# A decoder's attention loop: scores and values of two head pairs issued together

### Which function is being tuned?

```python
b, n, h, dh, nn = 16, 256, 16, 64, 2
q = (xn @ Wq).reshape(b, n, h, dh).transpose(0, 2, 1, 3)
k, v = jnp.split(x @ Wkv, 2, axis=-1)        # both to heads as q
k = jnp.concatenate([null_k, k], axis=2)
v = jnp.concatenate([null_v, v], axis=2)
q = _l2norm(q) * q_scale
k = _l2norm(k) * k_scale
sim = jnp.einsum('bhid,bhjd->bhij', q, k) * 8.0 + slopes * bias
sim = jnp.where(causal, -max, sim)
attn = jax.nn.softmax(sim, axis=-1)
out = jnp.einsum('bhij,bhjd->bhid', attn, v)
return out.transpose(0, 2, 1, 3).reshape(b, n, h * dh) @ Wout
```

### What does the change do?

In even steps PE does the scores of pairs g and g+1 one after the other, and in odd steps none. In odd steps it does the values of pairs g-4 and g-3 together, and in even steps none. DVE takes both score pairs in the even step, ahead of its copies to pT and its reciprocals. ScalarE reads two halves of the values' tile in even steps. The exponentials, the division, the transposes and the output projection keep one pair a step. The probability tile has slots for four pairs in place of three, pT for three in place of two; to make room, three tiles of the setup lie on top of tiles that are used later. The bank planner's guesses of how long a bank is held are other ones.

```diff
@@ -1169,9 +1169,7 @@
         b1 = [K["b1"], sb("b1_perturbed", [P, FC])]
         b2_col3 = sb("b2_perturbed_cols", [P, 3])
         wr = sb("router", [P, NE0])
-        bias_rows = sb("bias_rows", [3, 3 * D + NE0])
         bias_parts = sb("bias_parts", [P, 3 * D + NE0], BF16)
-        bias_work = sb("bias_work", [3, 2, 3 * D + NE0])
         pick = sb("l2_part_pick", [3, 3])
         ones = sb("l2_ones", [P, P], BF16)
         iota_p = sb("l2_iota_p", [P, 1], I32)
@@ -1190,7 +1188,6 @@
         null_v2 = sb("null_v2", [32, 2, DH1])
         null_ss = sb("null_ss", [32, 2])
         null_blk = sb("null_blk", [P, PAIRS1, 2, NULLS])
-        null_vblk = sb("null_vblk", [P, PAIRS1 * 36])
         null_out = sb("null_out", [P, D])
         w_null = sb("w_null", [P, H1, NULLS])
         dist = sb("dist", [P, N])
@@ -1243,7 +1240,7 @@
         rq = sb("rq", [P, NT, H1])
         nneg = sets(2, "nneg", [P, NT, H1, NULLS])
         nmin = sets(2, "nmin", [P, NT, H1])
-        NPR = 6
+        NPR = 8
 
         probs = sb("probs1", [P, NPR, 2 * (N + NULLS)])
         mag, tier = probs[:, 0, 0:F], probs[:, 1, 0:F]
@@ -1258,7 +1255,8 @@
         low = sb("low", [P, NPR, 2])
         sums = sb("sums1", [P, NPR, 2])
         rsums = sb("rsums1", [P, NPR, 2])
-        pT = sb("pT1", [P, 4, 3, P])
+        PTS = 6
+        pT = sb("pT1", [P, PTS, 3, P])
         pn = sets(2, "pn", [P, NT, H1, NULLS])
         pnT = sb("pnT", [P, N])
         w_qk = sb("w_qk", [P, H2, D])
@@ -1274,6 +1272,9 @@
         wq2T = p2T[:, 0:2].rearrange("p c (a n) -> p (c a) n", n=P)
         wk2T = p2T[:, 2:4].rearrange("p c (a n) -> p (c a) n", n=P)
         wv2T = s2n[:, 0].rearrange("p h k -> p (h k)").rearrange("p (c n) -> p c n", n=P)
+        bias_rows = s2n[0:3, 0].rearrange("p h k -> p (h k)")[:, 0:3 * D + NE0]
+        bias_work = p2T[0:3].rearrange("p c n -> p (c n)")[:, 0:2 * (3 * D + NE0)].rearrange("p (a n) -> p a n", a=2)
+        null_vblk = keys2[:, 0].rearrange("p h k -> p (h k)")[:, 0:PAIRS1 * 36]
 
         banks = [ctx.enter_context(nc.psum_tensor(f"pq{i}", [P, 512], F32)) for i in range(6)]
         o_ps = ctx.enter_context(nc.psum_tensor("pr_heads", [P, 2, N], F32))
@@ -1614,13 +1615,13 @@
                                        start=False, stop=(p == PAIRS2 - 1), skip_group_check=True)
                 mm.then_inc(ring.filled("y2", u), 1)
 
-            def scores(u, p):
+            def scores(u, p, held):
                 if p == 0:
                     for t in range(NT):
                         for j in range(2):
                             ring.wait_read(pe, "kT", u, t, j)
                             ring.wait_read(pe, "qT", u, t, j)
-                ps = [ring.open(pe, "s1", u, p, 0, held=0.5), ring.open(pe, "s1", u, p, 1, held=0.5, beside=("s1", u, p, 0))]
+                ps = [ring.open(pe, "s1", u, p, 0, held=held), ring.open(pe, "s1", u, p, 1, held=held, beside=("s1", u, p, 0))]
                 for t in range(NT):
                     w = (t + 1) * P
                     for i in range(2):
@@ -1635,7 +1636,7 @@
                 a = 2 * n % NPR
                 pe.wait_ge(*p_ready.at(2 * (n + 1)))
                 for i in range(2):
-                    ps = ring.open(pe, "p1T", u, p, i, held=0.5)
+                    ps = ring.open(pe, "p1T", u, p, i, held=0.5 if p % 2 else 0.75)
                     pe.transpose(ps[:, 0:P], probs[:, a, keys(i, P)], ident[:])
                     first_key = keys(i, N).start
                     for kt in range(2):
@@ -1649,14 +1650,15 @@
                     for t in range(NT):
                         for j in range(2):
                             ring.wait_read(pe, "v", u, t, j)
-                if n:
-                    pe.wait_ge(*o1_read.at(n))
+                unread = n - 1 if n % 2 == 0 else n
+                if unread > 0:
+                    pe.wait_ge(*o1_read.at(unread))
                 for i in range(2):
                     ring.wait_read(pe, "p1T", u, p, i)
                 for kt in range(2):
                     for i in range(2):
                         h = 2 * p + i
-                        b = (2 * n + i) % 4
+                        b = (2 * n + i) % PTS
                         tgt = o_ps[64 * i:64 * i + 64, n % 2]
                         if kt == 0:
                             pe.matmul(tgt[:, 0:N], v1[u][:, 0, h * DH1:(h + 1) * DH1],
@@ -1691,8 +1693,9 @@
             def first_step(g):
                 if PAIRS1 * U + 6 <= g < PAIRS1 * U + 22:
                     hold_late(g)
-                if g < PAIRS1 * U:
-                    scores(*divmod(g, PAIRS1))
+                if g % 2 == 0 and g < PAIRS1 * U:
+                    scores(*divmod(g, PAIRS1), 0.4)
+                    scores(*divmod(g + 1, PAIRS1), 0.6)
                 if 2 <= g < PAIRS1 * U + 2:
                     probs_T(*divmod(g - 2, PAIRS1))
 
@@ -1701,8 +1704,10 @@
                     heads_out(g - 5)
                 if (g - 17) % PAIRS1 == 0 and 0 <= g - 17 < PAIRS1 * U:
                     v2((g - 17) // PAIRS1)
-                if 3 <= g < PAIRS1 * U + 3:
-                    values(g - 3)
+                if g % 2:
+                    for n in (g - 4, g - 3):
+                        if 0 <= n < PAIRS1 * U:
+                            values(n)
 
             steps = dict(xT=x_T, hT=h_T, logits=router, up0=lambda u: up(u, 0), up1=lambda u: up(u, 1),
                          down0=lambda u: down(u, 0), down1=lambda u: down(u, 1), x1T=x1_T, null=null,
@@ -1893,12 +1898,12 @@
             def first_step(g):
                 if (g - 18) % PAIRS1 == 0 and 0 <= g - 18 < PAIRS1 * U:
                     v2((g - 18) // PAIRS1)
-                n = g - 4
-                if 0 <= n < PAIRS1 * U:
-                    act.wait_ge(*o1_full.at(n + 1))
-                    if n >= 4:
-                        act.wait_ge(*o1_used.at(n - 3))
-                    act.activation(o1T[:, n % 4, :], o_ps[:, n % 2], ACT.Copy).then_inc(o1_read.sem, 1)
+                for n in (g - 5, g - 4):
+                    if g % 2 == 0 and 0 <= n < PAIRS1 * U:
+                        act.wait_ge(*o1_full.at(min(g - 3, PAIRS1 * U)))
+                        if n >= 4:
+                            act.wait_ge(*o1_used.at(n - 3))
+                        act.activation(o1T[:, n % 4, :], o_ps[:, n % 2], ACT.Copy).then_inc(o1_read.sem, 1)
 
             def last_step(g):
                 u, p = divmod(g, PAIRS1)
@@ -1940,7 +1945,7 @@
             chain.add(dve.memset(bias_parts[:], 0.0))
             dve.memset(null_out[:], 0.0)
             dve.memset(pnT[:], 0.0)
-            dve.memset(null_vblk[:], 0.0)
+            dve.memset(null_vblk, 0.0)
             dve.memset(null_blk[:], 0.0).then_inc(cleared, 1)
             thr = K["thr"][:].bitcast(F32)
 
@@ -2157,11 +2162,11 @@
                 moments(u, 3, r3)
 
             def first_step(g):
-                u, p = divmod(g, PAIRS1)
-                if u < U:
-                    a = 2 * g % NPR
-                    if 2 * g >= NPR:
-                        m = g - NPR // 2
+                for n in (g, g + 1) if g % 2 == 0 and g < PAIRS1 * U else ():
+                    u, p = divmod(n, PAIRS1)
+                    a = 2 * n % NPR
+                    if 2 * n >= NPR:
+                        m = n - NPR // 2
                         ring.wait(dve, "p1T", m // PAIRS1, m % PAIRS1, 1)
                         dve.wait_ge(*pn_ready.at(m + 1))
                     dve.tensor_copy(probs[:, a:a + NT, N:N + 2 * NULLS].rearrange("q t (h n) -> q t h n", n=NULLS),
@@ -2177,11 +2182,11 @@
                         ins.then_inc(ring.read("s1", u, p, i), 1)
                 if 2 <= g < PAIRS1 * U + 2:
                     m = g - 2
-                    if m >= 2:
-                        dve.wait_ge(*o1_full.at(m - 1))
+                    if m >= PTS // 2:
+                        dve.wait_ge(*o1_full.at(m + 1 - PTS // 2))
                     for i in range(2):
                         ps = ring.wait(dve, "p1T", m // PAIRS1, m % PAIRS1, i)
-                        dve.tensor_copy(pT[:, (2 * m + i) % 4].rearrange("k t q -> k (t q)"), ps[:, 0:3 * P])\
+                        dve.tensor_copy(pT[:, (2 * m + i) % PTS].rearrange("k t q -> k (t q)"), ps[:, 0:3 * P])\
                             .then_inc(ring.read("p1T", m // PAIRS1, m % PAIRS1, i), 1)
                 if 1 <= g < PAIRS1 * U + 1:
                     a = 2 * (g - 1) % NPR
```

### What does the profiler show before the change?

One profiled execution on the slowest core, in us unless ns is written; L12 is line 12 of the kernel. 1 busy time (PEld: TensorE's weight loads), 2 busy tenths in 40 slices (PEclk: granted clock), 3 DMA queues, 4 the chain that ended last, 5 costly groups with the idle time before them and its releaser, 6 DMA issues. The chain is left out here.

```text
span 1864.3 us, 43667 instructions
## 1 busy us (share of the span) xinstructions
PE 1639.4 (88%) x15584; PEld 1268.3 (68%) x15584; DVE 1326.0 (71%) x4587; ACT 1140.5 (61%) x2772; POOL 1044.9 (56%) x1598
## 2 busy tenths in 40 slices
PE   7999899997999999999999999999878999499920
PEld 4566666666877777777777777776656777389920
DVE  6788888755678888888888888997647884601127
ACT  2566666553788887777787877776314775144412
POOL 4477777653345665656566666666431433175275
PEclk8999999999999999999999999999879999699965
DMA  4111111102000000000000000000013320355222
GB/s 101 50 49 55 56 55 56 52 8 84 18 1 2 1 7 6 4 7 9 7 9 7 9 4 5 5 4 6 7 59 105 94 85 19 102 76 78 57 65 85
DMA packets 80222, 70.23 MB, mean 38 GB/s; under 512 B 16000, under 2 KB 67082, under 8 KB 79882
## 3 DMA queue, kind: packets, MB, share of 16 engines
q1 hardware_dynamic: 74730, 56.33, 9.9%
q0 software_dynamic: 4608, 9.45, 3.6%
q10 hardware_dynamic: 672, 1.67, 0.2%
HBM read 26.52 MB, written 13.63 MB: 22 GB/s over the span
## 5 line engine op out<-in xcount | busy, mean ns | idle before, releaser
L2293 POOL TENSOR_SCALAR probs<-probs,rsums 128x128 f32<-128x128 f32 (+1 forms) x512 | 208.6, 426 | 295.1 <-DVE rsums L2190 294.4
L1056 POOL TENSOR_SCALAR at_least<-magnitudes,candidates 128x512 bf16<-128x512 f32 x128 | 198.7, 1567 | 99.2 <-DVE candidates L941 99.2
L1911 ACT ACTIVATE probs<-probs,low 128x130 f32<-128x130 f32 (+1 forms) x512 | 227.7, 460 | 6.3 <-DVE low L2174 6.2
L2174 DVE CUSTOM_DVE_ANT_0 probs<-dist,pq,nmin 128x128 f32<-128x128 f32 (+1 forms) x512 | 181.4, 410 | 67.9 <-PE pq L1627 67.9
L1013 DVE TENSOR_REDUCE negmax<-ps_scores 128x4 f32<-128x1024 f32 x128 | 156.2, 1220 | 52.6 <-PE ps_scores L632 51.6
L810 ACT ACTIVATE pT<-ps_scoresT 128x1024 f32<-128x1024 f32 x128 | 131.1, 1024 | 79.7 <-PE ps_scoresT L640 75.7
L2184 DVE COPY pT<-pq 128x384 f32<-128x384 f32 x256 | 130.2, 550 | 3.9 <-PE pq L1642 3.9
L1822 ACT ACTIVATE qn<-pq 128x512 f32<-128x512 f32 x128 | 77.2, 603 | 72.2 <-PE pq L1484 70.5
L3315 POOL DMA_INDIRECT m_x<-token_rows,m_idx_put x80 | 75.7, 947 | 79.6 <-DVE m_idx_put L3245 33.1
L1627 PE MATMUL pq<-k1T,q1T 64*128 64x128 f32 (+1 forms) x1024 | 119.3, 352 | 0.5 <-ACT k1T L1837 0.4
L3267 DVE COPY m_y<-pm 128x256 f32<-128x256 f32 x40 | 17.0, 425 | 139.5 <-PE pm L3153 139.5
(11 more groups left out here) (546 smaller groups left out, 5104.6 us busy)
## 6 DMA issues: line engine op xcount, KB each, us to landing
qkT<-qk_parts SPq DMA_DIRECT2D x48, 256.0 KB, 2.6
cqT<-cq_parts SPq DMA_DIRECT2D x24, 256.0 KB, 2.5
expert_answers<-m_y SPq DMA_DIRECT2D x40, 128.0 KB, 2.0
m_w<-in_L_ffn_moe_w_dram SPq DMA_DIRECT2D x16, 256.0 KB, 5.7
ckT<-ck_parts SPq DMA_DIRECT2D x24, 128.0 KB, 2.6
x<-in_x_dram SPq DMA_DIRECT2D x16, 128.0 KB, 2.2
qkT<-no_max_rows SPq DMA_DIRECT2D x16, 128.0 KB, 2.6
x_mid<-x SPq DMA_DIRECT2D x16, 128.0 KB, 1.8
```

Source lines behind the costliest of these rows:

```text
L1056: pool.tensor_scalar(at_least[:, a, :], mags[:, 512 * (a // 2):512 * (a // 2) + 512], cf[:, a:a + 1], None, ALU.is_ge).then_inc(mask_ready ...
L1911: ins = act.activation(probs[:, a, keys_nulls(i, w)], probs[:, a, keys_nulls(i, w)], ACT.Exp, bias=low[:, a, i:i + 1], scale=-1.0, accum_o ...
L2174: ins = dve.tensor_tensor_reduce(probs[:, a + t, keys(i, w)], dist[:, (1 - t) * P:N], ps[:, t * P:t * P + w], slopes[h], nmin[u][:, t, h:h ...
L2293: ins = pool.tensor_scalar(probs[:, a + t, keys(i, w)], probs[:, a + t, keys(i, w)], rsums[:, a + t, i:i + 1], 1.0, ALU.mult, ALU.mult)
```

### What were the times without the change?

| | |
|---|---|
| time, median of 3 runs | 1867.13 us (1865.39 to 1868.11) |
| profiled execution | 1866.03 us, span 1864.3 us |
| PE busy | 1639.4 us (88%) |
| DVE busy | 1326.0 us (71%) |
| ScalarE (ACT) busy | 1140.5 us (61%) |
| GpSimd (POOL) busy | 1044.9 us (56%) |
| from 700 to 800 us: PE, DVE, ACT, POOL busy | 97.92, 85.36, 78.38, 61.58 us |
| granted PE clock from 700 to 1200 us | 1.00 |

### What was predicted before the run?

The prediction took the matmul engine (PE), 98% busy in the middle of the second loop, as the bound: 1867 - 32 for borders + 26 for late probabilities, less a little that the waits hide, gave 1860 us, range 1837 to 1884.

### What happened to the run time?

Change in run time: +4.1%.

The changed kernel takes 1943.98 us (median; 1934.69 to 1950.55), the kernel before 1867.56 us (1861.97 to 1869.24) on the same chip: a ratio of 1.0408, 95% interval 1.0386 to 1.0430. The forecast was 1860 us, 1837 to 1884.

A forecast was written before the change was run, and what follows sets the result against it.

The forecast's parts named there:

- the engine that bounds it: Middle of the second loop: PE is busy 98% of the time at full clock, so any wait of PE lengthens the kernel.
- the borders saved: Second loop: borders between kinds of matmul paid every second step, about 0.5 us saved per two steps, 64 times, 32 us.
- the border into the values: PE, second loop: change of matmul kind before the values, put at 0.05 to 0.1 us.
- late probabilities: Odd steps' opening transposes: PE waits about 1 us after light even steps, one or two in four; 16 times 1.6 us, 26 us.
- The slack of 1.7 to 2.4 us: Kernel before: scores stand ahead of the transposes of the probabilities and leave them 1.7 to 2.4 us to spare.
- a little more: PSUM banks: four of six taken by scores cost a little more, with no number given.
- partly inside the same waits: PSUM banks: part of the small bank cost falls within PE's waits for the second pair's probabilities.

### Why was the prediction wrong?

**Main cause.** The matmul engine (PE) was the bound, and the change made it wait for what the paired scores had moved. Two score pairs in a row delay the vector engine's reciprocals, so the probabilities of the second pair come late. And their scores take four of the six PSUM banks in one burst, a rhythm for which the planner, which fixes at build time the bank of each result, often chose a bank still being read while another was free. Over the second loop PE idled 103.2 us, 27.0 before: waits for the probabilities went from 3.2 to 35.2 us, waits at banks, by the planner's list held against the trace, from 6.2 to 47.6 us. With nothing changed but the reciprocals, done between the two score pairs instead of behind them, the kernel went from 1943.98 to 1902.77 us (41 back). With nothing changed but which bank each result takes it ran in 1912.97 us (31 back). With both it ran in 1872.76 us, 71 of the 76 us back. Of the banks' 31 us about 20 came in with the change, as the same rule for the banks made the kernel before 11 us faster, too.

**Right: the engine that bounds it.** PE was taken as the bound, so that its waits count in full. Of the 82 us by which the profiled execution is longer, 76 are idle time of PE in the loop. Its busy time in all stayed (1639.4 and 1643.3 us), as two things pull against each other: the saved borders take time out of it, and a lower clock (granted 0.97 in the loop, 0.99 before) makes the same matmuls longer. With the reciprocals early PE was busy 807.6 us in the loop, against 823.0 before and 831.8 in the changed kernel.

**Right: the borders saved.** About 0.5 us in two steps, 32 us in all, was forecast for borders between kinds of matmul met half as often. The starts of the matmuls give 4.40 us before and 3.94 us after for the same work of two steps: 0.46 us, 29 us in all. The forecast also put the border into the values at 0.05 to 0.1 us; no run shows that one by itself, and the 0.46 us hold it. The Trainium skill, TensorEngine Tiling (Array Packing), section Key Properties, says that changing the tiling mode drains the engine, while another tile in the same mode doesn't. The trace agrees: before, PE's weight loads stood 0.33 us on average between scores of 64 rows and full transposes, 74 times over 512 us, and after the change 36 times.

**Wrong in size and place: late probabilities.** The mechanism was forecast: the second pair's probabilities come 6.6 us behind the first score matmul, because its own shift stands ahead of the reciprocals, and the odd step opens with their transposes. The trace shows 6.6 us (1362.61 to 1369.2). In the middle the size was about right, too: waits of about 1 us in one or two of four even steps were forecast, and waits of 1.0 us in one of four were measured, 2.1 us in 16 steps. But the forecast took the whole loop for the middle and arrived at 26 us. At the beginning and the end of the loop steps have few other stages and are shorter than the chain. In the last 14 steps the changed kernel took 14.1 us more than before, and 0.7 us less with the reciprocals early; in the first 16 it was 9.9 and then 3.7 us. In all it was 41 us. The waits were also the occasion for a lower clock, which the forecast didn't have. A part of the lateness comes from the paired values: they take 0.8 us out of the even step, in which this chain runs. With values back to one pair a step the kernel took 1914.37 us, 30 less, and the wait for the probabilities fell from 9.3 to 2.4 us in 512 us. The slack of 1.7 to 2.4 us that the forecast gave the kernel before was a middle value: between the end of GpSimd's division and the transposes its trace has 0.5 to 3.6 us in steps 16 to 64.

**Wrong: the step that failed most, "a little more" for banks.** Four of six banks with scores were put at next to nothing, as partly inside the same waits. They cost 31 us, 20 of them new. "Partly inside the same waits" holds for the middle only, where banks and early reciprocals alone gave back 27 and 10 us and together 31; over the whole kernel they add up (31 + 41 against 71 together). Nor was it plain shortage. In 8 steps of the middle PE idled 3.7 us at banks, 2.3 us of it while another bank was free. At 921.78 us it had waited 0.93 us for a bank whose reader, ScalarE, was in the middle of four feed-forward activations, and a bank with scores had been free for all of that time. The planner's order comes from guesses of how long a bank is held, and the new rhythm made them wrong more often. The right banks brought 16 steps of the middle from between 114.7 and 117.6 us to 109.1 or 109.2 us, with 107.2 before. A rule that costs 11 us at an even rhythm costs 31 at one in bursts.

**Where the saved borders went.** With both waits mended the kernel is still 5 us slower than before, and 16 us slower than the kernel before with the same bank rule, though it saves 29 us of borders. So by estimate (16 + 29) some 45 us of other cost stand in it, and no experiment shows what they are. The traces say only where they stand: in the loop PE idles 55.2 us, against 21.9 us in the kernel before with the same bank rule, and the granted clock is 0.98 against 1.00. Waits of another kind have grown in turn: PE's for the normalised context went from 6.7 us before to 13.9 us between 520 and 1300 us (3.7 us in the kernel before with the bank rule), and a wait of 6.9 us for a bank that ScalarE reads is there. What each of them is worth was not tried. With the values in twos and the scores single the kernel ran in 1875.34 us, 8 over before: the borders of the values didn't pay even alone.

### What carries over to other kernels?

Where one engine is the bound and works in order, putting like work together saves its borders but makes bursts: count what stands behind the burst on the other engines, put what is waited for (here the reciprocals) ahead of its second half, and redo any plan of buffers made for the old rhythm. Price a latency chain against the shortest steps, those of the filling and the draining of the pipeline above all, not against the mean step of the middle. When an engine waits for a buffer, look whether another one was free at that moment: wrong choice and shortage look the same in a list of waits. And try each remedy on the old kernel, too: a part of what it gives back may not have come in with the change.

### What did the runs show of the hardware?

Two short waits in a row were followed by a stretch at the lower clock, in a loop where PE is 90% busy. Timeline of PE in the changed kernel:

```profile
836.01 0.33 PE L1640 MATMUL pq<-ident,probs 128*128 128x128 f32 x1 [1.03 <-POOL probs L2298]
...
838.53 0.47 PE L1556 MATMUL pq<-ident,cn 128*128 128x128 f32 x1 [1.64 <-DVE cn L2055]
...
839.01 1.91 PE L1460 MATMUL pq<-ffn_w,hidden 128*128 128x128 f32 x8
```

The same eight matmuls take 1.06 us at 907.52. From 831 to 847 us the granted clock is 0.79 on average, a mix of 2.4 and 1.2 GHz, and 1.00 before and after; this pair of steps took 18.28 us where its like took 15.48. The same happened around 1070 us (18.18 us). Ten-us stretches from 640 and 1270 us show 0.84 and 0.83, behind waits of 1.09 and 1.87 us. Before, the clock was 1.00 from 600 to 1200 us. So these two places lost 2.8 and 2.7 us, and they are not all: in the changed kernel PE had the lower clock for 44 us of the time between the first and the last scores, before for less than 4 us, with the reciprocals early for 15 us, with the banks chosen anew for 25 us and with both for 26 us. At half the clock 44 us cost at most 22 us of the 79, an upper bound, as a slow clock costs nothing while PE waits. The Trainium skill, TensorE: Matmul & The Clock Gate, part The HAM clock gate, says that the clock follows how busy the engine has been of late. By that rule a wait can cost more than its length; the trace agrees here, with 2.8 us on top of these 2.7 us of waits. It does not each time: steps with the same two waits at 953.56 and 956.07 us kept the full clock.
